# Moving a selective scan's decays and states to PSUM, and its B and C rows to broadcast transfers

## The chip, the cores and the metric

The kernel runs on one core of one Trainium2 chip. The metric is device time in microseconds (us), the median of the runs shown. Engines by the profile's names: PE is TensorE (PEld its weight loads), ACT is ScalarE, DVE is VectorE, POOL is GpSimd, SP is the queue that issues the transfers.

## What is computed

A decoder of two layers over 128 sequences of 64 tokens, width 128; six sub-layers, each followed by residual and layer norm: a selective scan, a cross attention, a retrieval expert layer, a gated scan, an expert layer on the context, and a mixture of experts. The change is in the first. Cut to what matters:

```python
x_in, res = jnp.split(einsum('bld,ed->ble', x, in_proj_w), 2, -1)   # 256 channels each
u = silu(causal_conv4(x_in) + conv_b)
dt_in, Bm, Cm = jnp.split(einsum('bld,ed->ble', u, x_proj_w), [64, 80], -1)
dt = softplus(einsum('blr,er->ble', dt_in, dt_proj_w) + dt_proj_b)
A = -jnp.exp(A_log)                                  # 256 x 16 states
# per token t, from h = 0 at each sequence's start
h = exp(dt_t[:, :, None] * A) * h + (dt_t * u_t)[:, :, None] * B_t[:, None, :]
y_t = einsum('bdn,bn->bd', h, C_t)
y = (y + u * D_param) * silu(res)
x = layernorm(x + einsum('bld,od->blo', y, out_proj_w))
```

## The kernel before

Channels lie on the 128 partitions (256 channels are two halves), tokens along the free axis. The 8,192 tokens are cut into 16 chunks of 512 (eight sequences). In `mamba` the 16 states are taken in 8 pairs `p`; a *unit* is one pair and one half, a tile of 128 x 1024, so a chunk has 16 units. Per unit:

- ACT makes the decay `dA` (two exponentials of 504 columns each, line 366; the first column of each sequence stays zero, which resets the scan), into one of four SBUF buffers.
- PE spreads the pair's B and C rows over all partitions by matmuls with a selector (`spread`, line 228), B into PSUM `pB`, C into `pC`; rows are held as three bf16 parts, and one pass restores fp32. ACT copies `pB` to `bs` in SBUF (line 359).
- POOL makes `dbu = dt*u*B` (line 406), one of four SBUF buffers.
- DVE scans (line 475): `hs = dA*h + dbu` along the tokens, `hs` one of two SBUF buffers. Then it multiplies by C (line 484): `hc = hs*pC`.
- PE adds `hc` into PSUM `pY` with an identity matrix (two fp32 matmuls, each two rows in the profile, line 279).

Beside this, the next chunk is prepared and the last one finished, at fixed places between the units, all written out by hand with one semaphore per step: convolution as four shifted matmuls per half (`conv`), the gate projection (`res`), `xdbl`, the dt projection (`dtp`); ACT's `drive` and `gate` (silu of u and z), `high`, `softplus` (absolute value, relu, an exponential and a logarithm); DVE's `remainders` (the bf16 parts, lines 428 to 432), `correction` (438, 440), `step` (dt and dt*u, 447 and 449), `skip` (u*D + y, 456), `gated` (462), `normed` (466); POOL's `add_relu` (394). `centre` and `variance` are the output projection and the layer norm's matmuls. PSUM is full: `pB`, `pC`, `pY` two banks each, `mA` and `mB` one each. An engine works through its queue in order, so each wait holds up all that stands behind it.

SP loads weights, then a chunk's `xin` and `xre` (256 KB each). The weights of the cross attention (with its mask) and of the retrieval experts are issued during this layer. A selector `sel` is made by one DVE cast before the layer. Every sub-layer is a block, and engines meet at its end.

Of the kernel before, what the change touches and what calls it, by code (L numbers as in the profile page):

```python
# [16 lines left out]
F32 = mybir.dt.float32  # L17
# [72 lines left out]
def mamba(nc, g):  # L90

    ctx = ExitStack()
    with ctx:
# [4 lines left out]
            win=[128, 4 * 128], convw=[128, KCONV, INNER], convb=[128, HALF], xproj=[128, HALF, 128], dtb=[128, HALF], alog=[128, HALF, NSTATE], dpar=[128, HALF],  # L104
            woT=[128, HALF * 128]).items()}
# [3 lines left out]
        wout = sb("wout_c", [128, HALF, 128])  # L109
        xin = [sb(f"xin{q}", [128, CH]) for q in range(2)]  # L110
# [18 lines left out]
        yd = sb("yd", [128, HALF, CH])  # L129
        sq = sb("m_sq", [128, CH])  # L130
        rs = sb("m_rs", [128, CH])
        pB = ps("pB", [128, 2, CH])
        pC = ps("pC", [128, 2, CH])
        pY = ps("pY", [128, HALF, CH])
        mA = ps("mA", [128, CH])
        mB = ps("mB", [128, CH])

        s_w, s_wprep, s_wp, s_neg = sem("m_w"), sem("m_wprep"), sem("m_wp"), sem("m_neg")
        s_xin = [sem(f"s_xin{q}") for q in range(2)]
        s_B, s_C, s_ysum, s_xre = sem("s_B"), sem("s_C"), sem("s_ysum"), sem("s_xre")  # L140
        s_conv, s_res, s_xdbl, s_dtp, s_xc, s_var = (sem("s_" + n) for n in "conv res xdbl dtp xc var".split())
        s_bs, s_dA, s_u, s_z, s_hi, s_ab, s_ex, s_ln, s_sq, s_lnv, s_rs = (sem("s_" + n) for n in "bs dA u z hi ab ex ln sq lnv rs".split())
        s_dbu, s_t = sem("s_dbu"), sem("s_t")
        s_scan, s_hc, s_r1, s_mid, s_lo, s_wm1, s_c, s_dt, s_dtu, s_yd, s_yz, s_x1 = (
            sem("s_" + n) for n in "scan hc r1 mid lo wm1 c dt dtu yd yz x1".split())

        ld = g["in"]
        wready = 16 * (len(W) + 1)
        seqs = lambda ap: ap.rearrange("p (s t) -> p s t", t=S)

        def over_chunks(eng, body):

            for i in range(2):
                body(i, i % 2, i == 0, False)
            with eng.Fori(1, NCH // 2 - 1) as ib:
                for q in range(2):
                    body(ib * 2 + q, q, False, False)
            for i in range(NCH - 2, NCH):
                body(i, i % 2, False, i == NCH - 1)

        with nc.Block() as block:
            @block.sync
            def _(sp):
                for n in W:
                    sp.dma_start(W[n][:], ld[n]).then_inc(s_w, 16)
                sp.dma_start(dtproj[RANK:128, :], ld["dtproj"]).then_inc(s_w, 16)
                sp.dma_start(xin[0][:], ld["xT"][:, 0:CH]).then_inc(s_xin[0], 16)
                for later in ("cross", "experts"):
                    g["w"][later].load(sp, ld)

                def body(i, q, first, last):
                    if not last:

                        wait(sp, s_res, i)
                        sp.dma_start(xin[1 - q][:], ld["xT"][:, cols(i + 1)]).then_inc(s_xin[1 - q], 16)
# [3 lines left out]
                over_chunks(sp, body)  # L179

            @block.tensor
            def _(pe):
# [3 lines left out]
                for h in range(HALF):  # L186
                    mm = pe.matmul(mA[:, h * 128:(h + 1) * 128], W["woT"][:, h * 128:(h + 1) * 128], g["cen"][:],
                                   start=True, stop=True)
                mm.then_inc(s_wprep, 1)
                pe.wait_ge(s_wp, 1 + KCONV)  # L190

                def conv(n, q, h, xin_count):
                    if h == 0:
                        pe.wait_ge(s_xin[q], xin_count)
                        wait(pe, s_x1, n - 2)
                    m = (mA, mB)[h]
                    x3 = seqs(xin[q][:])
                    for k in reversed(range(KCONV)):
                        sh = KCONV - 1 - k
                        mm = pe.matmul(seqs(m[:])[:, :, sh:S], wconv[:, k, h * 128:(h + 1) * 128],  # L200
                                       x3[:, :, 0:S - sh], start=(sh == 0), stop=(k == 0))
                    mm.then_inc(s_conv, 1)

                def res(n, q):
                    pe.wait_ge(s_u, n + 1)
                    for h, m in ((0, mA), (1, mB)):
                        mm = pe.matmul(m[:], W["win"][:, INNER + h * 128:INNER + (h + 1) * 128], xin[q][:],
                                       start=True, stop=True)
                    mm.then_inc(s_res, 1)

                def xdbl(n, q):
                    pe.wait_ge(s_z, n + 1)

                    for h in range(HALF):
                        mm = pe.matmul(mA[:], W["xproj"][:, h, :], u[q][:, h, :], start=(h == 0), stop=(h == HALF - 1))
                    mm.then_inc(s_xdbl, 1)

                def dtp(n, q):
                    pe.wait_ge(s_hi, n + 1)
                    pe.wait_ge(s_r1, n + 1)  # L220
                    for h, m in ((0, mA), (1, mB)):
                        mm = pe.matmul(m[:], dtproj[RANK:128, h * 128:(h + 1) * 128], dtin[RANK:128, :], start=True, stop=True)
                    mm.then_inc(s_dtp, 1)

                def spread(row, m, q, done):

                    for j in range(2):
                        mm = pe.matmul(m[:, j, :], g["sel"][:, row + j, :], parts[q][:], start=True, stop=True)  # L228
                    mm.then_inc(done, 1)

                def centre(n):
                    pe.wait_ge(s_xre, 16 * (n + 1))
                    pe.wait_ge(s_yz, n + 1)
                    pe.matmul(mA[:], g["cen"][:], xre[:], start=True, stop=False)
                    for h in range(HALF):
                        mm = pe.matmul(mA[:], wout[:, h, :], yd[:, h, :], start=False, stop=(h == HALF - 1))
                    mm.then_inc(s_xc, 1)

                def variance(n):
                    pe.wait_ge(s_sq, n + 1)  # L240
                    pe.matmul(mB[:], g["avg"][:], sq[:], start=True, stop=True).then_inc(s_var, 1)

                def body(i, q, first, last):
                    xin_count = 16 if first else ((i + 1 - (1 - q)) // 2 + 1) * 16
                    for p in range(PAIRS):
                        P = i * PAIRS + p

                        def between():

                            if p < PAIRS - 2 or not last:  # L250
                                if p == PAIRS - 2:
                                    pe.wait_ge(s_lo, i + 2)
                                pe.wait_ge(s_bs, P + 2)
                                spread(2 * ((p + 2) % PAIRS), pB, q if p < PAIRS - 2 else 1 - q, s_B)
                            if not last and p < 2:
                                conv(i + 1, 1 - q, p, xin_count)
                            if not last and p == 2:
                                res(i + 1, 1 - q)
                            if not last and p == 3:
                                xdbl(i + 1, 1 - q)  # L260
                            if not last and p == 4:
                                dtp(i + 1, 1 - q)
                            if not first and p == 5:
                                if not last:
                                    pe.wait_ge(s_ab, i + 2)
                                centre(i - 1)
                            if not first and p == 6:
                                variance(i - 1)

                        if p == 0:  # L270
                            between()
                            wait(pe, s_yd, i)

                        for h in range(HALF):
                            pe.wait_ge(s_hc, P * 2 + h + 1)
                            if h == 1 and (p < PAIRS - 1 or not last):
# [1688 lines left out]
```

## Time and profile before

| | |
|---|---|
| median of 3 runs | 3577.7 us (3574.24 to 3578.43) |
| span of the profiled execution, first to last instruction | 3569.2 us; its own device time is not listed apart, the median of the runs is 8.5 us above the span |
| the first layer's block | from 7.1 to about 1362 us |
| busy over the whole span | PE 2785.2, DVE 2780.1, ACT 1858.2, POOL 1355.5 us |
| mean granted TensorE clock | 0.896 of full speed |
| moved by DMA | 32.50 MB, mean 9 GB/s |

Busy shares are means over six layers with different limits, so the rows that count are those of the first layer's stretch. A row of the timeline gives start, duration, engine, line, operation, tiles, and in brackets the engine's idle time before it with what ended it; neighbouring instructions of one line are merged (x2, x4), and their duration is then that of the group. A duration on DVE or POOL includes time in which the instruction had started and was held up.

### The profile page before, as it was taken

What the parts mean: (1) busy time and instruction counts of PE and PEld (TensorE: products, weight loads), DVE (VectorE), ACT (ScalarE), POOL (GpSimd) and SP (SyncE); (2) the same over time, 40 slices, a digit from 0 to 9 for tenths busy, and PEclk for the clock granted to TensorE, in tenths of its full rate; (3) what the DMA queues carried; (4) which work ended last, traced back from release to release, by engine and by line L of the source; (5) the groups of instructions that cost most, each with busy time, mean ns of one, the idle gap of its engine ahead of it and who ended that gap; (6) DMA issues with size and microseconds to landing.
All of it is one profiled execution on the core that took longest, in us unless ns stands there. A gap on an engine that the chain in (4) does not pass through costs nothing. (4 is left out here: it accounts for less than half of the span.)

```text
span 3569.2 us, 31954 instructions
## 1 busy us (share of the span) xinstructions
PE 2785.2 (78%) x9604; PEld 1325.4 (37%) x9604; DVE 2780.1 (78%) x4435; ACT 1858.2 (52%) x2742; POOL 1355.5 (38%) x436
## 2 busy tenths in 40 slices
PE   5777777777777766888758777777777887899999
PEld 2222222222322223444335444444443334444444
DVE  5999999999999994555489989998995554455555
ACT  4555555555555545666444434444444887444444
POOL 4867766766766670000044353535350000000000
PEclk8889888889888989999879888988888998999999
DMA  1000000000000000000000000000000002000000
GB/s 56 0 6 12 6 6 6 6 6 6 6 6 6 6 6 15 12 12 9 0 1 1 1 1 0 0 0 0 0 0 28 0 0 95 3 9 9 6 9 12
DMA packets 20476, 32.50 MB, mean 9 GB/s; under 512 B 5092, under 2 KB 6437, under 8 KB 20261
## 3 DMA queue, kind: packets, MB, share of 16 engines
q1 hardware_dynamic: 20388, 31.53, 2.7%
q8 instruction: 31, 0.51, 0.1%
q14 instruction: 57, 0.46, 0.0%
HBM read 27.33 MB, written 4.19 MB: 9 GB/s over the span
## 5 line engine op out<-in xcount | busy, mean ns | idle before, releaser
L406 POOL TENSOR_TENSOR dbu<-dtu,bs 128x1024 f32<-128x1024 f32 x256 | 868.6, 3414 | 334.3 <-ACT bs L359 249.6
L475 DVE TENSOR_TENSOR_SCAN hs<-dA,dbu 128x1024 f32<-128x1024 f32 x256 | 758.5, 2963 | 2.5 <-POOL dbu L406 2.5
L279 PE MATMUL pY<-hc,eye 128*128 128x512 f32 x1024 | 588.9, 707 | 145.5 <-DVE hc L484 145.3
L279 PEld LDWEIGHTS pY<-hc,eye 128*128 128x128 f32 x1024 | 216.3, 221 | 449.4 <-DVE hc L484 261.2
L366 ACT ACTIVATE dA<-dt,nega 128x504 f32<-128x504 f32 x512 | 325.9, 704 | 91.4 <-DVE hs L475 89.7
L1007 POOL TENSOR_TENSOR f_pairs<-f_T 128x1024 f32<-128x1024 f32 x16 | 31.2, 1950 | 810.0 <-DVE f_T L1191 810.0
L484 DVE TENSOR_TENSOR hc<-hs,pC 128x1024 f32<-128x1024 f32 x256 | 312.4, 1220 | 25.4 <-DVE hs L475 14.4
L359 ACT ACTIVATE bs<-pB 128x1024 f32<-128x1024 f32 x128 | 130.8, 1022 | 316.7 <-PE pB L228 313.4
L1677 PE MATMUL g_ps<-g_xs,gw_w 128*128 128x512 f32 x576 | 278.4, 607 | 0.0
L1090 PEld LDWEIGHTS f_ps<-eye,f_val 128*128 128x128 f32 x2048 | 238.4, 193 | 40.3 <-issue 21.4
L1090 PE MATMUL f_ps<-eye,f_val 128*128 128x128 f32 x2048 | 240.7, 277 | 15.5 <-DVE f_val L1270 15.5
L228 PE MATMUL pC<-parts,sel 96*128 96x512 bf16 x256 | 92.3, 448 | 196.0 <-DVE hc L484 195.9
L1738 ACT ACTIVATE g_sa<-g_ps,gw_b 128x512 f32<-128x512 f32 x144 | 98.9, 687 | 232.5 <-PE g_ps L1677 232.4
L1781 DVE SCALAR_TENSOR_TENSOR g_hid<-g_ps,gw_b,g_sa 128x512 f32<-128x512 f32 x144 | 107.6, 747 | 110.0 <-PE g_ps L1679 103.6
L1035 POOL TENSOR_TENSOR f_val<-f_ey,f_ea 128x2048 f32<-128x2048 f32 x48 | 173.0, 3620 | 37.7 <-DVE f_ea L1226 37.7
L1074 PE MATMUL f_ps<-f_km,f_xs 128*128 128x512 f32 x128 | 95.7, 917 | 113.0 <-DVE f_xs L623 111.3
L1167 ACT ACTIVATE f_val<-f_ey,f_ea 128x64 f32<-128x64 f32 x512 | 123.9, 333 | 101.2 <-DVE f_ea L1226 101.2
L1267 DVE TENSOR_TENSOR f_val<-f_reach,f_val 128x2048 f32<-128x2048 f32 x64 | 169.8, 2654 | 6.5
L1677 PEld LDWEIGHTS g_ps<-g_xs,gw_w 128*128 128x128 f32 x576 | 110.6, 194 | 148.0 <-issue 141.8
L1261 DVE TENSOR_TENSOR f_reach<-f_S,f_thr 128x2048 f32<-128x2048 f32 x64 | 146.5, 2289 | 9.7 <-issue 8.6
L1689 PE MATMUL g_ps<-g_hid,g_w 128*128 128x512 f32 x288 | 151.0, 606 | 0.7 <-DVE g_hid L1786 0.7
L1067 PE MATMUL f_ps<-f_xs,fw_wg 128*128 128x512 f32 x128 | 84.1, 744 | 54.3 <-ACT f_act_e L1151 31.5
(325 smaller groups left out, 5146.8 us busy)
## 6 DMA issues: line engine op xcount, KB each, us to landing
xin<-in_xT SPq DMA_DIRECT2D x16, 256.0 KB, 2.7
xre<-in_xT SPq DMA_DIRECT2D x16, 256.0 KB, 2.5
x_cin<-in_ctxT SPq DMA_DIRECT2D x16, 256.0 KB, 2.5
e_cT<-in_ctxT SPq DMA_DIRECT2D x16, 256.0 KB, 2.9
e_cr<-in_ctxrow SPq DMA_DIRECT2D x16, 256.0 KB, 3.5
out<-g_res SPq DMA_DIRECT2D x16, 256.0 KB, 2.0
gw_w<-in_w SPq DMA_DIRECT2D x1, 1152.0 KB
gw_w2T<-in_w2T SPq DMA_DIRECT2D x1, 576.0 KB
```

The lines of the kernel that those rows point to most:

```text
L279: mm = pe.matmul(pY[:, h, :], g["eye"][:], hc[h][:, j, :], start=(p == 0 and j == 0), stop=(p == PAIRS - 1 and j == 1))
L359: act.activation(bs[p % 2][:], pB[:], ACT.Copy).then_inc(s_bs, 1)
L366: a = act.activation(seqs(dA[k][:, j, :])[:, :, 1:S], seqs(dt[q][:, h, :])[:, :, 1:S], ACT.Exp, scale=nega[:, h, 2 * p + j:2 * p + j + 1])
L406: pool.tensor_tensor(dbu[k][:], dtu[q][:, h, None, :].to_broadcast([128, 2, CH]), bs[p % 2][:], ALU.mult).then_inc(s_dbu, 1)
L475: dve.tensor_tensor_scan(hs[h][:].rearrange("p j t -> p (j t)"), dA[k][:].rearrange("p j t -> p (j t)"), dbu[k][:].rearrange("p j t -> p ( ...
L484: dve.tensor_tensor(hc[h][:], hs[h][:], pC[:], ALU.mult).then_inc(s_hc, 1)
L1035: P_.done(pool.tensor_tensor(val[c][:].rearrange("p h (a b) -> p h a b", a=ROWS), ey[u][:, t, :].unsqueeze(2).to_broadcast([128, PKH, ROWS ...
L1090: mm = pe.matmul(pX[u][:, b, c * 128:(c + 1) * 128], val[c][:, h, b * 128:(b + 1) * 128], g["eye"][:], start=(h == 0), stop=(h == PKH - 1))
L1261: V_.done(dve.tensor_tensor(reach[:].rearrange("p h (a b) -> p h a b", a=ROWS), S_[u][:, 1, t, :].unsqueeze(2).to_broadcast([128, PKH, ROW ...
L1267: V_.done(dve.tensor_tensor(val[c][:], reach[:], val[c][:], ALU.mult), u, f"f{c}")
L1677: mm = pe.matmul(AB[k][:, j, :], W["w1"][:, e, j * FFN:(j + 1) * FFN], xs[u][:], start=True, stop=True)
L1689: mm = pe.matmul(ACC, w2[:, e * 128:(e + 1) * 128], hid[side(u, e)][:], start=False, stop=False)
```

## The change

All in `mamba` but for a few loads.

- `dA` (two buffers instead of four) and `hs` (one instead of two) are in PSUM; `hc` has four SBUF buffers instead of two. `pY` is one bank (one half at a time), and one bank `mm` carries every projection in turn. Units go half by half: `v` from 0 to 15 is pair `v % 8` of half `v // 8`.
- B and C: the 32 projected rows go from `bcr` in SBUF to a scratch in DRAM, and from there, pair by pair, to all partitions of `bc` (128 partitions x 2 x 4 KB). No bf16 parts, no `spread`, no copies by ACT. The `convw` weight borrows `bc` at the start.
- The softplus steps, dt, dt*u and the last multiply go from DVE to POOL; u*D becomes a matmul with a diagonal matrix `skipD`; ACT writes u and z before silu, does both silus in one call each, and names its table loads by hand.
- `ON_POOL`, a list of units whose C multiply would be on POOL, is empty.
- `sel` is made in the gated scan's block by POOL. The mask and the retrieval experts' weights are loaded in the cross attention's block.

The diff, cut:

```diff
-        dA = [sb(f"dA{k}", [128, 2, CH]) for k in range(4)]
+        bc = sb("bc", [128, PAIRS, 2, 2 * CH])
...
-        hs = [sb(f"hs{k}", [128, 2, CH]) for k in range(2)]
-        hc = [sb(f"hc{k}", [128, 2, CH]) for k in range(2)]
+        hc = [sb(f"hc{k}", [128, 2, CH]) for k in range(4)]
...
+        dA = [ps(f"dA{k}", [128, 2, CH]) for k in range(2)]
+        hs = ps("hs", [128, 2, CH])
+        pY = ps("pY", [128, CH])
+        mm = ps("mm", [128, CH])
+        scr = nc.dram_tensor("bc_rows", (2, 2 * NSTATE, CH), F32, kind="Internal").ap()
...
+        ON_POOL = ()
...
@@ SP @@
+                def rows(n, q, half):
+                    sp.wait_ge(s_hi, n + 1)
+                    for p in range(PAIRS):
+                        wait(sp, s_bc[p], (n - 1) * 16)
+                    sp.dma_start(scr[q], bcr[:]).then_inc(s_rows[q], 16)
+                    sp.wait_ge(s_rows[q], (half + 1) * 16)
+                def pair(q, p):
+                    two = scr[q].rearrange("(w n) t -> w n t", w=2)[:, 2 * p:2 * p + 2, :].rearrange("w j t -> w (j t)")
+                    sp.dma_start(bc[:, p, :, :], two[None, :, :].to_broadcast([128, 2, 2 * CH])).then_inc(s_bc[p], 16)
...
+                        rows(i + 1, 1 - q, (i + 1 - (1 - q)) // 2)
+                        for p in range(PAIRS):
+                            sp.wait_ge(s_dbu, i * UNITS + PAIRS + p + 1)
+                            sp.wait_ge(s_hcd, dved(i, PAIRS + p + 1))
+                            wait(sp, s_hcp, pooled(i, PAIRS + p + 1))
+                            pair(1 - q, p)
...
@@ PE, ahead of the sum of unit v @@
+                        if v == 0 and later(i, 1):
+                            res(i + 1, 1 - q, 1)
+                        if v == 2 and begun(i):
+                            centre(i - 1)
+                        if v == 3 and begun(i):
+                            variance(i - 1)
+                        if v == 5 and later(i, 1):
+                            xdbl(i + 1, 1 - q)
+                        if v == 6 and later(i, 1):
+                            dtp(i + 1, 0)
+                        if v == 8 and later(i, 1):
+                            dtp(i + 1, 1)
+                        if v == 10 and later(i, 2):
+                            conv(i + 2, q, 0, ((i - q) // 2 + 2) * 16)
+                        if v == 12 and later(i, 2):
+                            conv(i + 2, q, 1, None)
+                        if v == 14 and later(i, 2):
+                            res(i + 2, q, 0)
                         if p == 0:
+                            wait(pe, s_yd, 2 * i + h)
+                            pe.matmul(pY[:], skipD[:, h, :], u[q][:, h, :], start=True, stop=False)
...
@@ ACT @@
+                        wait(act, s_scan, i * UNITS + v - 1)
+                        for j in range(2):
+                            a = act.activation(seqs(dA[v % 2][:, j, :])[:, :, 1:S], seqs(dt[q][:, h, :])[:, :, 1:S],
+                                               ACT.Exp, scale=nega[:, h, 2 * p + j:2 * p + j + 1])
+                        a.then_inc(s_dA, 1)
+                        if v == 1 and later(i, 1):
+                            res_out(i + 1, 1 - q, 1)
+                        if v == 2 and later(i, 1):
+                            silu(i + 1, 1 - q)
+                        if v == 3 and begun(i):
+                            squares(i - 1)
+                        if v == 5 and begun(i):
+                            rsqrt(i - 1)
+                        if v == 6 and later(i, 1):
+                            high(i + 1)
+                        if v == 7 and later(i, 1):
+                            magnitudes(i + 1, 1 - q, 0)
+                        if v == 9 and later(i, 1):
+                            magnitudes(i + 1, 1 - q, 1)
+                        if v == 10 and later(i, 1):
+                            softplus(i + 1, 1 - q)
...
@@ POOL @@
+                        if h == 0:
+                            pool.wait_ge(s_bc[p], 16 * (i + 1))
+                        wait(pool, s_scan, i * UNITS + v - 3)
+                        pool.tensor_tensor(dbu[v % 4][:], dtu[q][:, h, None, :].to_broadcast([128, 2, CH]),
+                                           bc[:, p, 0, :].rearrange("p (j t) -> p j t", j=2), ALU.mult).then_inc(s_dbu, 1)
...
+                            if v == 12:
+                                remainder(i + 1, 1 - q)
+                            if v == 13:
+                                correction(i + 1, 1 - q)
+                            if v == 14:
+                                add_relu(i + 1)
+                            if v == 15:
+                                step(i + 1, 1 - q)
+                                drive(i + 1, 1 - q)
...
@@ DVE @@
+                            wait(dve, s_hcd, dved(i, v))
+                            to = hs
+                        dve.tensor_tensor_scan(flat(to[:]), flat(dA[v % 2][:]), flat(dbu[v % 4][:]), 0.0, ALU.mult, ALU.add)\
+                           .then_inc(s_scan, 1)
+                        if v == PAIRS:
+                            gated(n, i, q, 0)
+                        if v == 0 and begun(i):
+                            gated(n, i - 1, 1 - q, 1)
+                        if v not in ON_POOL:
+                            dve.wait_ge(s_scan, n + 1)
+                            if h == 0:
+                                dve.wait_ge(s_bc[p], 16 * (i + 1))
+                            wait(dve, s_ysum, n - 3)
+                            dve.tensor_tensor(hc[v % 4][:], hs[:], bc[:, p, 1, :].rearrange("p (j t) -> p j t", j=2),
+                                              ALU.mult).then_inc(s_hcd, 1)
...
@@ SP in cross(), behind its first two inputs @@
+                WM.load(sp, ld)
+                g["w"]["experts"].load(sp, ld)
...
@@ DVE in cross(), ahead of all its work @@
+                dve.wait_ge(WM.sem, WM.ready)
```

## Rows read from the trace of the kernel before

**Rows 1.** Busy time by stretch: PE, PEld, DVE, ACT, POOL; then granted clock, DMA.
```profile
129.20:1275.10 1145.90, 850.21 (x1848) 324.82 (x1848) 1120.08 (x603) 642.02 (x871) 809.91 (x239) 0.89 0.02 6
1328.50:1331.00 2.50, 2.50 (x8) 1.07 (x7) 2.47 (x3) 2.50 (x4) 2.50 (x2) 1.00 0.00 0
1352.00:1356.40 4.40, 4.40 (x6) 1.52 (x6) 0.00 (x0) 0.00 (x0) 0.00 (x0) 0.61 0.00 0
```

**Rows 2.** Single lines: duration in ns min/median/max, first and last start in us.
```profile
L475 DVE TENSOR_TENSOR_SCAN hs<-dA,dbu x256: 2271/3124/4449, 49.8 to 1343.5; 128x1024 f32<-128x1024 f32 x128
L484 DVE TENSOR_TENSOR hc<-hs,pC x256: 1203/1221/1223, 54.2 to 1345.8; 128x1024 f32<-128x1024 f32 x128
L406 POOL TENSOR_TENSOR dbu<-dtu,bs x256: 2334/3376/4682, 47.3 to 1335.2; 128x1024 f32<-128x1024 f32 x128
L394 POOL TENSOR_TENSOR wm<-wm,rl x16: 2338/4276/4283, 42.4 to 1250.2; 128x1024 f32<-128x1024 f32 x16
```

**Rows 3.** Groups, 129.2 to 1275.1 us: busy us, mean ns of one, idle before.
```profile
L475 DVE TENSOR_TENSOR_SCAN hs<-dA,dbu 128x1024 f32<-128x1024 f32 x224 | 660.3, 2948 | 0.0
...
L449 DVE TENSOR_TENSOR dtu<-dt,u 128x1024 f32<-128x1024 f32 x14 | 45.5, 3249 | 0.5
```

**Rows 4.** Timeline of DVE in the ninth chunk.
```profile
731.55 2.28 DVE L475 TENSOR_TENSOR_SCAN hs<-dA,dbu 128x1024 f32<-128x1024 f32 x1
...
735.16 3.23 DVE L475 TENSOR_TENSOR_SCAN hs<-dA,dbu 128x1024 f32<-128x1024 f32 x1
...
739.56 3.12 DVE L475 TENSOR_TENSOR_SCAN hs<-dA,dbu 128x1024 f32<-128x1024 f32 x1
```

**Rows 5.** Timeline of POOL at the same time.
```profile
733.89 6.64 POOL L406 TENSOR_TENSOR dbu<-dtu,bs 128x1024 f32<-128x1024 f32 x2 [5.66 <-DVE hs L475]
```

**Rows 6.** Timeline of DVE before the first scan: dt, then dt*u, which reads it.
```profile
44.74 1.23 DVE L447 TENSOR_TENSOR dt<-wm,ln 128x1024 f32<-128x1024 f32 x1 [2.45 <-POOL wm L394]
46.00 1.23 DVE L449 TENSOR_TENSOR dtu<-dt,u 128x1024 f32<-128x1024 f32 x1
```

**Rows 7.** Timeline of DVE at the end of the layer.
```profile
1349.09 1.41 DVE L456 SCALAR_TENSOR_TENSOR yd<-u,m_dpar,pY 128x512 f32<-128x512 f32 x2 [2.08 <-PE pY L279]
...
1361.02 0.69 DVE L466 TENSOR_TENSOR resid<-mA,m_rs 128x512 f32<-128x512 f32 x1 [9.26 <-ACT m_rs L353]
...
1362.12 0.42 DVE L623 TENSOR_SCALAR x_xs<-resid 128x512 f32<-128x512 f32 x1
```

**Rows 8.** Groups of POOL in the retrieval expert layer.
```profile
L1020 POOL TENSOR_SCALAR f_far<-f_sel 128x1024 f32<-128x1024 f32 x16 | 45.6, 2848 | 1.4
```

**Rows 9.** Timeline of ACT in the ninth chunk.
```profile
735.04 2.53 ACT L366 ACTIVATE dA<-dt,nega 128x504 f32<-128x504 f32 x4
...
753.43 0.69 ACT L335 ACTIVATE rl<-mB,m_dtb 128x512 f32<-128x512 f32 x1
...
755.23 1.28 ACT L340 ACT_TABLE_LOAD   x1
756.53 1.06 ACT L340 ACTIVATE ln<-ex 128x1024 f32<-128x1024 f32 x1
```

**Rows 10.** Timeline of PE at the end of the layer and the start of the next.
```profile
1328.94 1.88 PE L236 MATMUL mA<-yd,wout_c 128*128 128x512 f32 x4
...
1353.51 2.90 PE L236 MATMUL mA<-yd,wout_c 128*128 128x512 f32 x4
...
1366.40 1.91 PE L683 MATMUL x_ps<-x_xs,cen 128*128 128x512 f32 x2
```

**Rows 11.** DMA queue in 2960 to 3020 us: packets, MB, share of 16 engines.
```profile
q1 hardware_dynamic: 4608, 8.39, 42.0%
```

**Rows 12.** DMA issues: KB each, median us from issue to landing.
```profile
xw_mask<-in_mask SPq DMA_DIRECT2D x2, 256.0 KB, 3.8
...
xw_bx<-in_bx SPq DMA_DIRECT2D x1, 0.5 KB, 2.0
```

**Rows 13.** Timeline of DVE before the layer.
```profile
4.57 2.28 DVE L1885 CAST sel<-sel_f 96x4096 bf16<-96x4096 f32 x1
```

More of the change, by code:

```diff
@@ L142, in mamba @@
[L142 to L145, printed above, removed]
+        rs = sq
+        dA = [ps(f"dA{k}", [128, 2, CH]) for k in range(2)]
+        hs = ps("hs", [128, 2, CH])
+        pY = ps("pY", [128, CH])
@@ L166, in _ @@
                 sp.dma_start(dtproj[RANK:128, :], ld["dtproj"]).then_inc(s_w, 16)
[L167 to L175, printed above, removed]
+                sp.dma_start(convw, ld["convw"]).then_inc(s_w, 16)
@@ L181, in _ @@
+                sp.wait_ge(s_res, 2)
+                sp.dma_start(xin[0][:], ld["xT"][:, cols(2)]).then_inc(s_xin[0], 16)
+                rows(0, 0, 0)
+                sp.wait_ge(s_wp, 1 + KCONV)
+                for p in range(PAIRS):
+                    pair(0, p)
+                for i in range(NCH):
+                    body(i, i % 2)
             @block.tensor
@@ L225, in spread @@
[L225 to L229, printed above, removed]
-                def centre(n):
+                        a = pe.matmul(seqs(mm[:])[:, :, sh:S], wconv[:, k, h * 128:(h + 1) * 128],
+                                      x3[:, :, 0:S - sh], start=(sh == 0), stop=(k == 0))
+                    a.then_inc(s_conv, 1)
@@ L239, in variance @@
+                    a.then_inc(s_xc, 1)
                 def variance(n):
                     pe.wait_ge(s_sq, n + 1)
[L241 to L268, printed above, removed]
-                        if p == 0:
[L271 to L276, printed above, removed]
-                                spread(NSTATE + 2 * ((p + 1) % PAIRS), pC, q if p < PAIRS - 1 else 1 - q, s_C)
-                            for j in range(2):
-                                mm = pe.matmul(pY[:, h, :], g["eye"][:], hc[h][:, j, :], start=(p == 0 and j == 0),
-                                               stop=(p == PAIRS - 1 and j == 1))
-                            mm.then_inc(s_ysum, 1)
-                            if h == 0 and p:
-                                between()
@@ L386, in _ @@
+                for h in range(HALF):
+                    res_out(0, 0, h)
+                silu(0, 0)
+                high(0)
+                for h in range(HALF):
+                    magnitudes(0, 0, h)
+                softplus(0, 0)
+                for h in range(HALF):
+                    conv_out(1, 1, h)
+                res_out(1, 1, 0)
                 over_chunks(act, body)
@@ L391, in _, with remainder, correction @@
             def _(pool):
+                def remainder(n, q):
+                    pool.wait_ge(s_ex, n + 1)
+                    pool.tensor_scalar(wm1[:], dtu[q][:], 1.0, -1.0, ALU.add, ALU.add).then_inc(s_wm1, 1)
+                def correction(n, q):
+                    pool.wait_ge(s_wm1, n + 1)
+                    pool.tensor_tensor(wm1[:], dtu[q][:], wm1[:], ALU.subtract).then_inc(s_c, 1)
                 def add_relu(n):
@@ L409, in _, with step, drive @@
-                add_relu(0)
-                over_chunks(pool, body)
+                def step(n, q):
+                    pool.wait_ge(s_t, n + 1)
+                    pool.wait_ge(s_ln, n + 1)
+                    pool.tensor_tensor(dt[q][:], wm1[:], dt[q][:], ALU.add).then_inc(s_dt, 1)
+                def drive(n, q):
+                    pool.wait_ge(s_dt, n + 1)
+                    pool.wait_ge(s_u, n + 1)
+                    pool.tensor_tensor(dtu[q][:], dt[q][:], u[q][:], ALU.mult).then_inc(s_dtu, 1)
@@ L412, in _ @@
+                remainder(0, 0)
+                correction(0, 0)
+                add_relu(0)
+                step(0, 0)
+                drive(0, 0)
+                for i in range(NCH):
+                    body(i, i % 2)
+                normed(NCH - 1)
             @block.vector
```

407 lines of the change are left out of this document (194 added, 213 removed).

## The prediction

> **What bounds the kernel now.** I first set stretches of the span side by side [rows 1]. In 129.2 to 1275.1 us, 14 chunks of the first layer, VectorE is busy 1120 of 1146 us, GpSimd 810, ScalarE 642. So VectorE's queue sets the pace, and a saving elsewhere is worth nothing until it changes VectorE's waits or durations. The answers for single lines give the period [rows 2]: the first scan starts at 49.8 and the 256th at 1343.5, so a chunk of 16 units takes (1343.5 - 49.8) / (255 / 16) = 81.2 us. They also show where VectorE's time is odd: all 256 multiplies by C (line 484) lie between 1.203 and 1.223 us, while a scan takes 2.271 to 4.449, mean 2.95 [rows 3].
>
> The timelines say why [rows 4, 5]. With GpSimd idle, the scan at 731.55 takes 2.28. GpSimd then runs two products from 733.89 for 6.64 us, until 740.53, where two undisturbed ones take 2 x 2.33 [rows 2]; the scans inside take 3.23 and 3.12, and the second ends 2.15 us after GpSimd stopped, as if it had only then begun. The two engines hold each other up, and the extra stands on both queues. The multiply reads one operand in SBUF and one in PSUM and is never lengthened; the scan reads both in SBUF.
>
> **The change, part by part.** *VectorE.* After, the scan reads the decay in PSUM and only dbu in SBUF, and writes PSUM. No row shows such a scan. Below it is bounded by 2.27 (the clean one), above by 2.95 (held up as now). I take 2.28: the multiply is the nearest row, with one SBUF operand and never slowed. The multiply will read the state in PSUM and C in SBUF, again one of each: 1.22. With a single state buffer each of the two waits for the other; such a wait on the own engine costs 46.00 - 44.74 - 1.23 = 0.03 [rows 6]. A unit is 2.28 + 1.22 + 2 x 0.03 = 3.56, sixteen are 57.0. Of the side work two gated multiplies of 512 elements stay, 0.69 each as the one of that form [rows 7]. The bf16 splitting, softplus chain, dt, dt*u, skip and final multiply leave VectorE; the largest, dt*u, is 3.25 a chunk [rows 3]. Sum: 57.0 + 1.4 = **58.4 us a chunk** against 81.2. "All 16 C multiplies on the vector engine" moves nothing: ON_POOL is empty, and all 16 are there today.
>
> *GpSimd.* Sixteen products at 2.33 and four tensor_tensor of 1,024 at 2.34 (contended 4.28) [rows 2], one tensor_scalar (2.85 [rows 8], an upper end, as VectorE is busy beside it there) and half a product for the 512-wide final multiply: 37.3 + 9.4 + 2.9 + 1.2 = 50.8. That hides under 58.4, with four dbu buffers between. At the chunk's end it is nearly critical. Counted from the end of scan 0, the exponential of the next softplus is there at 33.3 (below); remainder, dbu 13, correction, dbu 14, add, dbu 15, step, drive and dbu 0 of the next chunk follow, 2.9 + 8 x 2.34 = 21.6, so 54.9, and the next scan 0 is due near 56.
>
> *ScalarE.* The copies of B go. It keeps the decays (2.53 for two units, 1.3 each [rows 9]), but into two PSUM buffers instead of four in SBUF: decay v can start when scan v-2 ends, and is due a multiply and a unit later, 1.3 + 3.6 = 4.9. So a gap has 3.6 us for other work. Softplus is an exponential and a logarithm, 1.06 each as the logarithm now, and two table loads of 1.28 [rows 9], 4.7. It stands behind multiply 7 (ends 26.9), its sum (1.7), a projection (0.9), two magnitudes (2 x 0.69 [rows 9]) and decay 10 (1.3): 32.2. It ends at 36.9, decay 11 is ready at 38.2 and due at 38.3: nothing to spare.
>
> *TensorE.* The broadcasts by matmul go; each chunk has 52 fp32 matmuls (32 sums, 8 convolution, 2 skip, 10 others). Two of them, four rows, take 1.88 in a stretch with a granted clock of 1.00 (2.4 GHz), and 2.90 in one at 0.61, mostly at 1.2 GHz [rows 1, 10]. At some 0.86 each they are 44.7 us a chunk, under 58.4. But one PSUM bank now carries all projections, in turns with ScalarE. Centring stands behind the sum of unit 1: multiply 1 ends at 5.5, 1.7 for its sum, 2.6 for centring, 1.4 for copy and square, 1.3 for decay 4: 12.5, due at 12.6. At 1.2 GHz the matmuls of this chain double and VectorE waits 4.2 us; the softplus chain, behind one sum and one projection, is then 2.5 late. The granted clock is 0.89 now [rows 1], so 22% of the time is at the lower level: 0.22 x 6.7 = 1.5. I take 1.6 for all these waits: **60 us a chunk**.
>
> *DMA.* B and C are broadcast by pair: 128 partitions x 8 KB = 1.05 MB, eight a chunk, 8.39 MB, issued by SP behind multiply 8 + p and needed by unit p of the next chunk. A later layer moved just 8.39 MB in 60 us at 42.0% of 16 engines [rows 11], 25.2 us of full work: 3.15 a pair. The far bound is the mask, also a broadcast: 256 KB land in 3.8 us, while 0.5 KB take 2.0 [rows 12]; 4 x 1.8 + 2 = 9.2. If DMA led, a chunk would be 8 pairs + 2 for landing + dbu 2.3 + units 7 and 8 with a gated multiply 7.8, so 8T + 12.1. T = 3.15 gives 37, hidden; it leads from T = 5.8. I take the layer's row, whose byte count is the same.
>
> A page differs here. The Trainium skill, "DMA: Bandwidth & Descriptors", section Bandwidth, lists 6.15 us for 1 MB into 128 partitions. By it a chunk would be 61.3 and the whole 3260; no row here shows one transfer of 1 MB.
>
> *Ends.* Start: the cast of sel leaves (2.28 [rows 13]), but the first chunk's projections pass one bank in series, and GpSimd takes five steps where VectorE had four: first scan near 52 against 49.8, between 48 and 56. Tail: 18.5 us from the last scan [rows 2] to 1362 [rows 7]; the skip (1.41 [rows 7]) and a table load of 1.28 go, a copy of 0.6 comes: 16.4. Cross layer: the mask is loaded only there, and VectorE's first copy waits for it: its issue behind two inputs and 3.8 to land [rows 12] end near 1368, where TensorE used that copy at 1366.4 [rows 10]: +2. The expert weights, loaded behind it, are needed a layer later and cost nothing.
>
> *Sum.* The layer ends at 52 + 15 x 60 + 54 (15 units of the last chunk) + 16.4 = 1022 instead of 1362: -340, and +2. The profiled execution spans 3569.2 us; the median of the runs, 3577.7, is 8.5 above, and I keep that distance: 3577.7 - 338 = **3240**.
>
> **Rivals.** *Chains in the one bank* (0.2). Clock and turns cost both waits in every chunk: 58.4 + 6.7 + 1 = 66; the layer ends at 1112: 3330. For: margins of 0.1. Against: TensorE will be fuller than now, and the fuller stretch above had the higher clock.
>
> *The scan still collides with GpSimd* (0.11). Then GpSimd leads: 16 x 3.38 + 4 x 4.28 [rows 2] + 2.9 + 2.1 = 76.2; the layer ends at 1265: **3483**. For: scans beside GpSimd were slowed. Against: the multiply. A page bears on it: the Trainium skill, "SBUF — State Buffer", section "Who interferes with whom", says that a vector instruction with at most one SBUF input doesn't contend with GpSimd. By that rule this rival falls; the multiply agrees, no row shows it for a scan.
>
> *The broadcasts lead* (0.09). All 128 partitions read the same 8 KB of HBM. If that costs what the mask did, T = 9.2 gives 85.7 a chunk, and the layer ends at 1408: **3626, slower than before**. It decides from T = 8.8 (82.5 a chunk), 119 GB/s; from 5.8 to 8.8 it only eats the gain. Against: the mask shared the queue with other loads. I give 0.06 to more than 8.8.
>
> **How the numbers follow.** Forecast 0.6 (3200 to 3300); the chains reach 3340 at 66.6 a chunk. At the low end there are no waits and a start at 48: 3240 - 15 x 1.6 - 4 = 3212, and 3200 with a unit 0.05 shorter. 3200 to 3340 leaves out the last two rivals. 0.2% is what a measurement of this kernel can tell: faster 0.93, within it 0.01, slower 0.06.
>
> **What would show it.** Scan: minimum and median both near 2.28. Product: 2.34. First and last scan 60 us a chunk apart. VectorE waits shortly, on ScalarE's decays at units 4 and 11. DMA moves some 134 MB more, and no wait of GpSimd names it. I am wrong if the scan's median is near 3, if VectorE idles over 4 us a chunk, or if GpSimd waits on DMA.

## The result and the profile after

Median after the change: **3247.3 us** (3244.7 to 3250.1, 4 runs); the kernel before beside it 3578.1 (3574.2 to 3578.7, 4 runs). The ratio is 0.9075, 95% interval 0.9062 to 0.9088. The profiled execution spans 3242.5 us.

The three lines that set the pace (one line's view: ns min/median/max, first and last start in us), the counterpart of [rows 2]:

```profile
L538 DVE TENSOR_TENSOR_SCAN hs<-dA,dbu x256: 2298/2299/2299, 59.1 to 1017.0; 128x1024 f32<-128x1024 f32 x128
...
L549 DVE TENSOR_TENSOR hc<-hs,bc x256: 1210/1225/1226, 61.5 to 1019.3; 128x1024 f32<-128x1024 f32 x128
...
L474 POOL TENSOR_TENSOR dbu<-dtu,bc x256: 2340/2356/2387, 56.7 to 1004.6; 128x1024 f32<-128x1024 f32 x128
```

A scan took 2271 to 4449 ns before; now all 256 lie between 2298 and 2299, and the products of GpSimd no longer spread either. A chunk takes (1017.0 - 59.1) / (255 / 16) = 60.1 us against 81.2. The stretch of the layer, and 800 us in its middle, with the columns of [rows 1] (start and end, length, busy time of PE, PEld, DVE, ACT, POOL, granted clock, DMA share, GB/s):

```profile
60.00:1030.00 970.00, 763.17 (x1614) 283.93 (x1614) 916.84 (x544) 581.42 (x838) 806.06 (x345) 1.00 0.42 139
150.00:950.00 800.00, 645.89 (x1375) 241.84 (x1374) 762.48 (x454) 500.34 (x718) 684.27 (x292) 1.00 0.45 150
```

VectorE is still the bound (917 of 970 us), GpSimd is now at 806, and the granted clock is 1.00 throughout, the 2.4 GHz level, where it was 0.89. What is left between VectorE's instructions, in its timeline in the middle of the layer:

```profile
513.90 2.30 DVE L538 TENSOR_TENSOR_SCAN hs<-dA,dbu 128x1024 f32<-128x1024 f32 x1
516.23 1.23 DVE L549 TENSOR_TENSOR hc<-hs,bc 128x1024 f32<-128x1024 f32 x1
517.59 2.30 DVE L538 TENSOR_TENSOR_SCAN hs<-dA,dbu 128x1024 f32<-128x1024 f32 x1
519.92 1.23 DVE L549 TENSOR_TENSOR hc<-hs,bc 128x1024 f32<-128x1024 f32 x1
```

A unit is 517.59 - 513.90 = 3.69 us. The multiply follows its scan after 0.03 us, but the next scan follows the multiply after 517.59 - 516.23 - 1.23 = 0.13. The waits of VectorE and of GpSimd up to 1060 us (us in total, times, longest):

```profile
DVE hs L538 <- POOL dbu L474: 44.9, 1, 44.9
DVE x_gqs L924 <- DMA xm_mask<-in_mask: 15.6, 1, 15.6
...
POOL dbu L474 <- DVE hs L538: 100.3, 84, 1.8
POOL wm L442 <- ACT dtu L367: 69.1, 16, 42.8
```

VectorE waits once for GpSimd, at the start; for ScalarE's decays it waits 1.6 us in the whole layer, six times, each time at unit 14. GpSimd waits for VectorE's scans, and no wait of it names a transfer. The page's DMA part, queue and issue row (issues: KB each, us to landing):

```profile
q1 hardware_dynamic: 55972, 166.81, 15.5%
...
bc<-bc_rows SPq DMA_DIRECT2D x128, 1024.0 KB, 5.3
```

### The profile page after: what moved, and what is told of

It is laid out like the page before. It is cut to its first block and busy times, and to the rows that moved or that the text cites. A ratio compares the mean times of both kernels' runs of the same rounds, so it can differ in the third digit from the quotient of the medians.

```text
span 3242.5 us, 30576 instructions
## 1 busy us (share of the span) xinstructions
PE 2590.4 (80%) x9156; PEld 1244.9 (38%) x9156; DVE 2417.1 (75%) x4288; ACT 1726.8 (53%) x2614; POOL 1249.0 (39%) x517
## 5 line engine op out<-in xcount | busy, mean ns | idle before, releaser
L306 PE MATMUL pY<-hc,eye 128*128 128x512 f32 x1024 | 505.0, 616 | 202.4 <-DVE hc L549 202.3
L538 DVE TENSOR_TENSOR_SCAN hs<-dA,dbu 128x1024 f32<-128x1024 f32 x256 | 588.4, 2299 | 79.4 <-POOL dbu L474 44.9
L474 POOL TENSOR_TENSOR dbu<-dtu,bc 128x1024 f32<-128x1024 f32 x256 | 599.1, 2357 | 101.6 <-DVE hs L538 100.3
L306 PEld LDWEIGHTS pY<-hc,eye 128*128 128x128 f32 x1024 | 177.2, 189 | 522.0 <-DVE hc L549 382.1
L549 DVE TENSOR_TENSOR hc<-hs,bc 128x1024 f32<-128x1024 f32 x256 | 313.1, 1223 | 9.9
L231 PE MATMUL mm<-xin,wconv 128*128 128x512 f32 (+3 forms) x256 | 116.8, 600 | 3.7 <-ACT u L335 1.6
L1197 ACT ACTIVATE f_S<-f_ps 128x2048 f32<-128x2048 f32 x16 | 30.0, 1878 | 153.1 <-PE f_ps L1123 153.1
```

The lines of the kernel that those rows point to most:

```text
L306: a = pe.matmul(pY[:], g["eye"][:], hc[k][:, j, :], start=False, stop=(p == PAIRS - 1 and j == 1))
L474: pool.tensor_tensor(dbu[v % 4][:], dtu[q][:, h, None, :].to_broadcast([128, 2, CH]), bc[:, p, 0, :].rearrange("p (j t) -> p j t", j=2), A ...
L538: dve.tensor_tensor_scan(flat(to[:]), flat(dA[v % 2][:]), flat(dbu[v % 4][:]), 0.0, ALU.mult, ALU.add)\
L549: dve.tensor_tensor(hc[v % 4][:], hs[:], bc[:, p, 1, :].rearrange("p (j t) -> p j t", j=2), ALU.mult).then_inc(s_hcd, 1)
```

## The experiments

All start from the changed kernel and alter only what the diff stands for; the diffs are cut (buffer indices, and the waits that go with them, are left out), and line numbers move by a few. The kernel before, run beside them, had medians of 3571.6 to 3579.8 us. Where a ratio to it with its 95% interval is given, the time is a median of four or five executions; all others are of a single execution, against a spread of some 5 us between executions of the changed kernel.

**Where the scan's operands lie.** Theory: a VectorE instruction that reads two operands in SBUF and a GpSimd operation exclude each other, and the decays' place decides the gain. First half of the decays, then the state, then all decays back in SBUF.

```diff
-dA = [ps(f"dA{k}", [128, 2, CH]) for k in range(2)]
+dA = [sb("dA0", [128, 2, CH]), ps("dA1", [128, 2, CH])]
```

> The decay buffer of the even units goes back to SBUF, that of the odd units stays in PSUM. Theory: a scan with two SBUF inputs and a GpSimd instruction exclude each other, so a chunk cannot be shorter than the even scans plus all of GpSimd's work, 8 x 2.30 + 52.0 = 70.4 us; 66 to 72 us a chunk, 3340 to 3440 in all; even scans 3 us and more in the median, odd ones 2.30, products above 2.36. Rival: the gain came from the side work that left VectorE, and where the decay lies is nothing to the scan: all scans 2.30, 60.1 us a chunk, 3247.

```diff
-hs = ps("hs", [128, 2, CH])
+hs = sb("hs", [128, 2, CH])
```

> The state goes back to SBUF (still one buffer), so that the multiply by C reads two SBUF operands and the scan still one. Theory: now the multiplies exclude GpSimd: 16 x 1.22 + 52.0 = 71.5 us a chunk, 3420 to 3440 in all; scans stay at 2.30, multiplies go to 2 us and more, products to 3. Rival: only the scan collides: multiplies 1.22, 60.1 us a chunk, 3247.

```diff
-dA = [ps(f"dA{k}", [128, 2, CH]) for k in range(2)]
+dA = [sb(f"dA{k}", [128, 2, CH]) for k in range(2)]
-hc = [sb(f"hc{k}", [128, 2, CH]) for k in range(4)]
+hc = [sb(f"hc{k}", [128, 2, CH]) for k in range(2)]
```

> Both decay buffers stand in SBUF (and two multiply results instead of four, to make room); the states stay in PSUM and all else is as in the changed kernel. Theory (a scan that reads two SBUF operands and any GpSimd operation exclude each other, whatever else was moved): every scan is now such a scan, so a chunk can't be shorter than 16 x 2.30 + 52.0 of GpSimd = 88.8 us if nothing overlaps; with the units' ends as the only overlap 86 to 89 us a chunk, 3660 to 3705 us in all, slower than the kernel before. Rival A (each such scan adds what half of them added in the run with the even decays in SBUF, 9.3 us for 8): 60.1 + 18.6 = 78.7 us a chunk, about 3545 us. Rival B (the gain came from the smaller load on the vector engine alone and the decays' place is worth little once that is off): under 66 us a chunk, under 3345 us.

Measured: 3394.0, 3450.6 and 3574.3 us. The lines of scan, product and multiply in the three kernels, in that order:

```profile
L538 DVE TENSOR_TENSOR_SCAN hs<-dA,dbu x256: 2298/2300/4341, 58.3 to 1163.8; 128x1024 f32<-128x1024 f32 x128
L474 POOL TENSOR_TENSOR dbu<-dtu,bc x256: 2336/2355/4361, 55.8 to 1150.5; 128x1024 f32<-128x1024 f32 x128
```
```profile
L538 DVE TENSOR_TENSOR_SCAN hs<-dA,dbu x256: 2290/2291/2293, 60.8 to 1214.2; 128x1024 f32<-128x1024 f32 x128
L474 POOL TENSOR_TENSOR dbu<-dtu,bc x256: 2333/3324/3422, 58.4 to 1201.8; 128x1024 f32<-128x1024 f32 x128
L549 DVE TENSOR_TENSOR hc<-hs,bc x256: 1224/1226/3266, 63.2 to 1216.5; 128x1024 f32<-128x1024 f32 x128
```
```profile
L538 DVE TENSOR_TENSOR_SCAN hs<-dA,dbu x256: 2300/2909/4489, 61.2 to 1342.7; 128x1024 f32<-128x1024 f32 x128
L474 POOL TENSOR_TENSOR dbu<-dtu,bc x256: 2337/4335/4359, 58.7 to 1334.9; 128x1024 f32<-128x1024 f32 x128
```

The first run holds both cases in one kernel. Three scans of it in a row, with the decay in PSUM, in SBUF and in PSUM:

```profile
506.54 2.30 DVE L538 TENSOR_TENSOR_SCAN hs<-dA,dbu 128x1024 f32<-128x1024 f32 x1
...
510.23 3.19 DVE L538 TENSOR_TENSOR_SCAN hs<-dA,dbu 128x1024 f32<-128x1024 f32 x1
...
515.27 2.30 DVE L538 TENSOR_TENSOR_SCAN hs<-dA,dbu 128x1024 f32<-128x1024 f32 x1
```

Of its 128 scans with the decay in SBUF 112 are lengthened (median 3.40), of the 128 others none. So the line's median of 2.30 hides them. With the state in SBUF it is the other way round: the scan, one operand in PSUM, stays at 2.29, and the multiply, now with two in SBUF, takes up to 3.27. Either side can pay, the VectorE instruction or the GpSimd operation beside it: the multiply's median stays at 1.23, not 2 and more as expected (123 of 256 are lengthened), and the product's goes to 3.32; in the first run only 47 of 256 products are lengthened. Periods by first and last scan are 69.4, 72.4 and 80.4 us a chunk; the first time lies in the expected range, the second some 11 us above it. The Trainium skill, "SBUF — State Buffer", section "Who interferes with whom", says that a vector instruction with two SBUF inputs contends with a GpSimd instruction that reads SBUF. The rows agree, now also for a scan, with one exception that stands below.

The third run decides the main question, and misses the size. 3574.3 is the time of the kernel before: **with the decays in SBUF, all the rest of the change together wins nothing**. The two multiply buffers that this run has fewer play no part: GpSimd waits just twice in the layer, at its start (44.8 us) and at its end (16.6). The limit was in the right place, as the stretch 150 to 950 us shows, GpSimd busy 798 of 800 us:

```profile
150.00:950.00 800.00, 580.04 (x1033) 217.28 (x1032) 720.07 (x336) 378.15 (x536) 798.43 (x218) 0.84 0.33 111
```

But the expected floor of 88.8 took each scan as excluding GpSimd for its whole 2.30. The timelines of VectorE and GpSimd have it smaller:

```profile
556.27 2.91 DVE L538 TENSOR_TENSOR_SCAN hs<-dA,dbu 128x1024 f32<-128x1024 f32 x1
...
594.21 2.90 DVE L538 TENSOR_TENSOR_SCAN hs<-dA,dbu 128x1024 f32<-128x1024 f32 x1
...
598.50 2.30 DVE L538 TENSOR_TENSOR_SCAN hs<-dA,dbu 128x1024 f32<-128x1024 f32 x1
```
```profile
548.38 21.55 POOL L474 TENSOR_TENSOR dbu<-dtu,bc 128x1024 f32<-128x1024 f32 x5
...
594.93 5.60 POOL L442 TENSOR_SCALAR wm<-dtu 128x1024 f32<-128x1024 f32 x1
```

A product grows from 2.34 to a median of 4.34, so a scan takes 2.0 us from it; the other 0.3 run beside it. The tensor_scalar of GpSimd is the exception. The scan at 598.50 starts and nearly ends inside it and isn't lengthened. The tensor_scalar did grow, from 3.63 in the changed kernel to 5.60; but it started while the scan at 594.21 was running, and 2.0 us is what a product loses to one scan. So the second scan seems to have cost neither side anything, in all 15 chunks. In the run with the state in SBUF it is plain, on GpSimd and on VectorE:

```profile
537.48 3.63 POOL L442 TENSOR_SCALAR wm<-dtu 128x1024 f32<-128x1024 f32 x1 [1.78 <-ACT dtu L367]
```
```profile
539.24 1.23 DVE L549 TENSOR_TENSOR hc<-hs,bc 128x1024 f32<-128x1024 f32 x1
```

A multiply with two SBUF operands stands wholly inside the tensor_scalar, and both have their undisturbed lengths. There the Trainium skill's rule, by which this GpSimd operation should contend too, doesn't hold; why stays open. With 52.0 us of GpSimd's own work a chunk, 15 scans at 2.0 give 82.0; measured 80.4. Rival A's 78.7 was nearer than the theory's number, but its straight line has no mechanism, and the filled GpSimd is the theory's. Rival B is excluded. What the move of the decays is worth without the rest of the change, no run shows; nor are the broadcast transfers in place of TensorE's matmuls priced by themselves.

**The transfers.** Each pair's broadcast is sent twice, the second after the first has landed.

```diff
 sp.dma_start(bc[:, p, :, :], two[None, :, :].to_broadcast(...)).then_inc(s_bc[p], 16)
+sp.wait_ge(s_bc[p], 32 * n + 16)
+sp.dma_start(bc[:, p, :, :], two[None, :, :].to_broadcast(...)).then_inc(s_bc[p], 16)
...
-pool.wait_ge(s_bc[p], 16 * (i + 1))
+pool.wait_ge(s_bc[p], 32 * (i + 1))
```

> Each pair's broadcast is sent twice, the second after the first has landed; nothing else is changed. Theory (the period is 8T + 12.1 us where transfers lead): with 3.97 us for one transfer's packets now, T = 2 x 3.97 + 1.4 of landing = 9.3, 86.6 us a chunk, 3640 to 3700 in all, slower than the kernel before, with GpSimd waiting on the transfers. Rival: at 42% of the DMA engines' time there is room for twice as much: 60.1 us a chunk, 3247.

Measured: 3720.4 us, slower than the kernel before and 20 us above the expected range; 89.3 a chunk. The waits of GpSimd, the stretch 150 to 950 us, and two issues of SP, of a pair's first transfer and the next pair's:

```profile
POOL dbu L476 <- DMA bc<-bc_rows: 603.7, 96, 8.3
```
```profile
150.00:950.00 800.00, 512.51 (x937) 188.40 (x938) 517.50 (x308) 341.22 (x488) 461.38 (x199) 0.83 0.61 195
```
```profile
517.09 0.42 SPq L185 DMA_DIRECT2D bc<-bc_rows  x1
...
526.53 0.42 SPq L185 DMA_DIRECT2D bc<-bc_rows  x1
```

So the third rival's mechanism exists: GpSimd waits for the transfers. Its formula comes near where it can be tried: a pair follows the last after 526.53 - 517.09 = 9.4 us, and 8 x 9.4 + 12.1 = 87.3 against 89.3. By half of 9.4, 4.7 for one transfer, the formula gives 8 x 4.7 + 12.1 = 50 us for the changed kernel; that is an estimate, hidden under 60 with some 10 us to spare.

**The side work.** The four steps remainder, correction, dt and dt*u go back from GpSimd to VectorE, the addition of relu stays.

```diff
-pool.tensor_scalar(wm1[:], dtu[q][:], 1.0, -1.0, ALU.add, ALU.add).then_inc(s_wm1, 1)
+dve.tensor_scalar(wm1[:], dtu[q][:], 1.0, -1.0, ALU.add, ALU.add).then_inc(s_wm1, 1)
```

(and `correction`, `step`, `drive` likewise)

> Four of the steps that the change gave to GpSimd (remainder, correction, dt, dt*u) are back on VectorE; decays and state stay in PSUM. Theory: VectorE sets the pace, so they cost their own time there, 0.7 + 3 x 1.23 = 4.4 us a chunk, up to 10.4 if the three with two SBUF inputs are each held up by a product: 64.5 to 70.5 us a chunk, 3317 to 3413 in all. Rival: the side work had been free between the scans, and the whole gain is the scans' shortening: 60.1 us a chunk, 3247.

Measured: 3350.9 us, 67.0 a chunk. The groups of VectorE (busy us, mean ns of one):

```profile
L525 DVE TENSOR_TENSOR dtu<-dt,u 128x1024 f32<-128x1024 f32 x16 | 19.6, 1225 | 0.5
...
L511 DVE TENSOR_SCALAR wm<-dtu 128x1024 f32<-128x1024 f32 x16 | 10.9, 684 | 29.0 <-ACT dtu L367 29.0
```

Four steps are 3 x 1.22 + 0.68 = 4.3 us a chunk; the other 2.6 are waits: a chunk's first product now starts only behind dt*u on VectorE, and the first scan waits for it. The move is worth about 104 us, but only on top of the decays' place, by the run with all decays in SBUF.

**The wait ahead of the scan.** Is the 0.13 us the order of the scan's three waits? In the first run the wait for VectorE's own multiply comes first; in the second VectorE's loop over chunks is written out with the old order; in the third both.

```diff
+wait(dve, s_hcd, dved(i, v))
 dve.wait_ge(s_dA, n + 1)
 dve.wait_ge(s_dbu, n + 1)
-wait(dve, s_hcd, dved(i, v))
 dve.tensor_tensor_scan(...)
```
```diff
-over_chunks(dve, body)
+for i in range(NCH):
+    body(i, i % 2)
```

> VectorE's scan waits first for its own last multiply, then for decay and product, instead of last. Theory: the 0.13 us between a multiply's end and the next scan's start is the way the three waits are issued, since a single wait on the own engine costs 0.03: 0.1 less in 256 units, 3222. Rival: the gap belongs to the scan or to the multiply's result landing, whatever the order: 3247.

> VectorE's loop over the middle chunks is written out, nothing else. Theory (the 0.13 us ahead of each scan is the order of the waits, the same against constants and registers: the unrolled first and last chunks of the changed kernel show it too): units stay at 3.69, a chunk at 59.9 to 60.1, 3243 to 3248 us. Rival (registers cost it): 3.6 us a unit, 3222 us.

> VectorE's loop written out and the scan's wait for its own engine's multiply put ahead of those for ScalarE and GpSimd. Theory (the order of waits against constants decides which wait the instruction itself carries; the four unrolled chunks of the run with the order alone had 58.25 to 58.9 us): 58.5 us a chunk, 16 x 1.5 = 24 us less, about 3223 us. Rival (ScalarE's decays, which were a wait of some units, take it back): 59.5 us or more a chunk, 3238 us or more.

Measured: 3255.4 (ratio 0.9097, 0.9081 to 0.9114), 3244.7 (0.9067, 0.9054 to 0.9081) and 3224.6 us (0.9019, 0.9004 to 0.9035). Timelines of VectorE, order alone inside the loop, then order written out:

```profile
510.08 2.30 DVE L539 TENSOR_TENSOR_SCAN hs<-dA,dbu 128x1024 f32<-128x1024 f32 x1 [0.19 <-DVE hc L550]
512.41 1.22 DVE L550 TENSOR_TENSOR hc<-hs,bc 128x1024 f32<-128x1024 f32 x1
513.82 2.30 DVE L539 TENSOR_TENSOR_SCAN hs<-dA,dbu 128x1024 f32<-128x1024 f32 x1 [0.19 <-ACT dA L393]
```
```profile
510.59 2.30 DVE L539 TENSOR_TENSOR_SCAN hs<-dA,dbu 128x1024 f32<-128x1024 f32 x1 [0.38 <-ACT dA L393]
512.92 1.23 DVE L550 TENSOR_TENSOR hc<-hs,bc 128x1024 f32<-128x1024 f32 x1
514.18 2.30 DVE L539 TENSOR_TENSOR_SCAN hs<-dA,dbu 128x1024 f32<-128x1024 f32 x1
```

The first expectation missed: inside the loop, where the waits compare with register values, the gap grew to 0.19, while the four chunks outside the loop had 0.03. The second came true: written out with the old order the gap stays at 0.13, and the time is that of the changed kernel. Against constants it is 514.18 - 512.92 - 1.23 = 0.03, and the period 58.7 us. Neither part does it alone. (Writing the loop out takes away the registers and the loop together; that it's the registers is inferred.) The 0.38 ahead of the scan at 510.59 is new: the softplus chain on ScalarE, which delays the decay of unit 11 once the units are 0.1 us shorter (15 times in the layer).

**A multiply or two on GpSimd**, which the list of the change provides for:

```diff
-ON_POOL = ()
+ON_POOL = (4,)
```

(and `(4, 8)` in the second)

> The C multiply of unit 4 is made by GpSimd in every chunk. Theory: VectorE sets the pace alone, so it loses 1.22 + 0.13 a chunk, 21 us in all, while GpSimd's 52.0 us a chunk become 54.4 under 58.7: 3226. Rival: GpSimd's queue is late for the next products or for the next chunk's dt: no gain, 3245 to 3260.

> The C multiplies of units 4 and 8 are made by GpSimd. Theory: 2.7 us a chunk less on VectorE, 57.4, and 56.7 on GpSimd, just under it: 3205. Rival: with 0.7 us left GpSimd's queue leads at the chunk's end: 58 to 60 us a chunk, 3215 to 3247.

Measured: 3251.5 (0.9084, 0.9066 to 0.9102) and 3269.8 us (0.9141, 0.9116 to 0.9167): nothing won, then a loss, slower than either expectation of it. The waits of VectorE with one moved, then with two:

```profile
DVE hs L538 <- ACT dA L393: 44.5, 27, 3.4
```
```profile
DVE hs L538 <- POOL dbu L474: 77.0, 16, 44.9
DVE hs L538 <- ACT dA L393: 56.9, 30, 3.2
```

ScalarE's decays, on time to half a us in the changed kernel, are late as soon as one unit is 1.2 us shorter, and with two moved GpSimd is late too (15 times beside the one at the start). VectorE's 1.22 come back as waits.

**The ends.** The first chunk's four steps on VectorE; then this with the written-out order and with the cross layer's wait for the mask moved to the mask's first use.

```diff
 for i in range(NCH):
     body(i, i % 2)
...
-dve.wait_ge(WM.sem, WM.ready)
 dve.tensor_scalar(gqs[:], W["gq"][:], HD ** -0.5, None, ALU.mult)
...
+dve.wait_ge(WM.sem, WM.ready)
 V_.done(dve.tensor_scalar(mb[u][:], mask[...], -1.0, BIG, ALU.add, ALU.mult), u, "mb")
```

> For the first chunk alone, remainder, correction, dt and dt*u run on VectorE, which has nothing else to do there. Theory: GpSimd's five steps ahead of the first scan (3.64 + 4 x 2.35 = 13.0 us) become 0.7 + 3 x 1.23 on VectorE and one of 2.35 on GpSimd with some 0.3 for hand-overs, 7.0: first scan at 53 instead of 59.1, 3241. Rival: the first scan waits for the broadcasts then: 57 to 59, 3246.

> The same, and the first chunk's softplus chain on VectorE, and the cross layer's wait for the mask moved from VectorE's start to the mask's first use. Theory: 5 us of the mask's landing leave the path at the layer's start, and some 1 us at the first chunk: 3216 to 3218 us. Rival (what follows in the cross layer waits for the context's rows that land at the same time, so nothing is won there): 3222 us.

Measured: 3244.8 us (0.9064, 0.9046 to 0.9082), no gain that can be told: the first scan comes at 57.9, as the rival had it, but it waits 5.4 us for ScalarE's first decay and not for the broadcasts; and **3216.5 us (0.8985, 0.8972 to 0.8998), the fastest of all**. In that kernel the first scan starts at 55.5, and the cross layer's first centring is no longer behind the mask (timelines of the changed kernel, then of this one):

```profile
1031.65 0.46 PE L660 MATMUL x_ps<-cen,xw_xwoT 128*128 128x128 f32 x2 [3.07 <-PEq L164]
...
1039.52 2.05 PE L730 MATMUL x_ps<-x_cin,cen 128*128 128x512 f32 x2 [7.29 <-DVE x_xs L668]
```
```profile
1005.13 0.77 PE L681 MATMUL x_ps<-cen,xw_xwoT 128*128 128x128 f32 x2 [3.08 <-PEq L164]
...
1007.97 2.05 PE L751 MATMUL x_ps<-x_cin,cen 128*128 128x512 f32 x2 [1.85 <-issue]
```

From the layer's first matmul to this one are 7.9 us in the one, 2.8 in the other.

## Why the prediction was right

The forecast was 3240, the result 3247, by the mechanism it named: the scan freed of GpSimd, and VectorE's queue shorter. Its steps:

- **The scan** was taken at 2.28 between 2.27 and 2.95; it is 2.30. The choice by the nearest row, the multiply that was never slowed, was right. The second rival was the real alternative, as the run with all decays in SBUF shows; its price was too low, 76.2 us a chunk and 3483 against 80.4 and 3574: it took GpSimd's products at 3.38, the median of a kernel where not each of them met a scan (3.78 in the mean of that run), and the tensor_scalar at 2.9 (5.48).
- **VectorE's own waits** were the mis-sized term: two of 0.03 a unit, from one row of two instructions with nothing else to wait for [rows 6]. The multiply's is 0.03, the scan's 0.13, 1.6 us a chunk more. The written-out order shows that 0.03 could be had. A gated multiply adds 0.45 to its unit rather than 0.69: 16 x 3.69 + 2 x 0.45 = 59.9.
- **The waits on the bank and the clock**, 1.6 us a chunk, didn't come: the granted clock was 1.00 in this stretch, where the prediction carried the old 0.89 over. Whether the clock alone spared them, no run shows. This error and the last one are of one size and opposite sign, by luck: 60 against 60.1 is closer than the steps deserved. The first rival didn't happen, and the six short waits came at unit 14, not at units 4 and 11; but the tight margin at unit 11 was real, as units shortened by 0.1 us turned it into a wait of 0.38 in each chunk.
- **GpSimd** needs 20 x 2.357 + 3.63 + 1.27 = 52.0 instead of 50.8, still hidden. The tensor_scalar isn't at most 2.85, which was called an upper end, but 3.63:

```profile
L442 POOL TENSOR_SCALAR wm<-dtu 128x1024 f32<-128x1024 f32 x16 | 58.1, 3631 | 69.1 <-ACT dtu L367 69.1
L450 POOL TENSOR_TENSOR wm<-wm,rl 128x1024 f32<-128x1024 f32 x16 | 37.8, 2361 | 0.1
...
L464 POOL TENSOR_TENSOR resid<-m_xc,m_sq 128x512 f32<-128x512 f32 x16 | 20.3, 1268 | 35.0 <-ACT m_sq L384 35.0
```

- **The transfers** occupy at most 0.45 x 60.1 / 8 = 3.4 us of the 16 engines a pair (stretch 150 to 950 us, with the chunk's own loads in it), near the forecast from the later layer (3.15). What counts when they lead is more, 4.7. The Trainium skill, "DMA: Bandwidth & Descriptors", section Bandwidth, has 6.15 us for 1 MB, measured on transfers that GpSimd issues; here SP issues them, and 1 MB lands in 5.3 us from its issue, so the trace is below the page.
- **The ends.** The first scan was forecast near 52, between 48 and 56; it starts at 59.1. The chain into it shows where, on GpSimd:

```profile
43.27 3.64 POOL L442 TENSOR_SCALAR wm<-dtu 128x1024 f32<-128x1024 f32 x1 [42.82 <-ACT dtu L367]
46.99 2.35 POOL L446 TENSOR_TENSOR wm<-dtu,wm 128x1024 f32<-128x1024 f32 x1
```

  Five steps and the first product take 59.1 - 43.3 = 15.8 us, and the exponential ahead of them ends only at 43.2, 38.7 after the layer's start at 4.5. In the kernel before it ended 33.2 us after the layer's start (40.3 - 7.1), and the first scan followed 9.5 us later:

```profile
39.25 1.06 ACT L338 ACTIVATE ex<-ab 128x1024 f32<-128x1024 f32 x1
```

  So what stands ahead of the exponential, the turns of the one bank among it, costs 5.5 us more, and GpSimd's five steps 6.4: 11.9 us, where 52 against 49.8 - 2.28 had allowed 4.5. They were named, not summed. The tail is 14.6 us instead of 16.4 (1017.0 to 1031.6). The mask costs 5.4 us at the cross layer's second centring (9.8 us after the layer's start against 4.4), not 2: it lands in 5.1 rather than 3.8, and its issue stands behind the layer's start.

The sum: start +7.1, pace +3.9 (957.9 from first to last scan against 15 x 60 + 54), tail -1.8, mask +3.4; median and span are 4.8 apart instead of 8.5, -3.7, and the later layers make up -1.7 (1041.4 to 3242.5 against 1366.4 to 3569.2). That is +7.2 of the +7.3. The -3.7 is luck too: the 8.5 was no fixed distance. Where an execution's own time is on record, it is 1.8 to 2.2 us above its span; by that the profiled execution of the kernel before was some 6.5 us quicker than the median (an estimate).

## What to carry to other kernels

Before moving work between two engines, look for instructions of both whose durations spread while those of another line never do, and ask which operands differ; moving one operand to PSUM was here the condition of the whole gain. Without it the rest was worth nothing, and with it four steps taken off the bound engine were worth another 104 us. Look at the instructions of each operand's place apart: a line's median over both hid the slow half. Price a wait on the own engine from a row with the same set of waits, and look which of several waits comes last. An engine that shows hardly any waits may still be at its limit: a trial that shortens the bound by a few tenths tells it.

## What was not expected of the hardware

- One and the same wait for the engine's own multiply costs 0.03 us (first of three, loop written out), 0.13 (last, in the loop or not) or 0.19 (first, in the loop with register values), once a unit.
- GpSimd's tensor_scalar with one input and two operations takes 3.63 us, longer than a tensor_tensor with two inputs (2.36), and 5.3 times VectorE's 0.68 for the same.
- A scan with two SBUF operands takes 2.0 us of its 2.30 from GpSimd's product. An instruction of that kind that starts inside a running tensor_scalar is not lengthened (a scan of 2.30, a multiply of 1.23).
- TensorE's granted clock rose from 0.89 to 1.00 in a layer that was changed for other engines, and fell back to 0.84 where GpSimd led again.
